# Counting edges for two nodes at a time in half the partitions, with a re-ordered prologue

**Profile.** One profiled execution on the slowest core, in us unless ns is written; L12 is line 12 of the kernel. 1 busy time (PEld: TensorE's weight loads), 2 busy tenths in 40 slices (PEclk: granted clock), 3 DMA queues, 4 the chain that ended last, 5 costly groups with the idle time before them and its releaser, 6 DMA issues.

```text
span 491.9 us, 14023 instructions
## 1 busy us (share of the span) xinstructions
PE 426.4 (87%) x5370; PEld 351.6 (71%) x5370; DVE 350.6 (71%) x941; ACT 302.1 (61%) x597; POOL 347.5 (71%) x340
## 2 busy tenths in 40 slices
PE   1005777799899999999999999999999999998995
PEld 1005535578688878887887788878887888887894
DVE  6994767797876877677777767777778678766611
ACT  8859874366875676466655755666567456664510
POOL 2647688777777877777777777777777777777700
PEclk9999958799999999999999999999999999999999
DMA  9876314456667676776776768767777686765211
GB/s 233 207 218 174 83 43 134 143 167 200 181 210 225 197 209 213 216 221 192 234 202 202 196 207 246 215 183 229 214 203 233 174 259 200 226 193 152 57 49 29
DMA packets 74555, 90.61 MB, mean 184 GB/s; under 512 B 7719, under 2 KB 69224, under 8 KB 74487
## 3 DMA queue, kind: packets, MB, share of 16 engines
q1 hardware_dynamic: 63767, 68.47, 46.2%
q0 software_dynamic: 10720, 21.20, 16.3%
HBM read 83.24 MB, written 6.40 MB: 182 GB/s over the span
## 4 chain that ended last, share of the span: by engine, by line
PE 68%; POOL 9%; DVE 8%; issue 5%; ACT 5%; DMA 3%; DVEq 1%; SPq 0%; ACTq 0%
PE bank L1203 27%; PE bank L1248 16%; PE bank L1164 10%; POOL gathered L550 8%; PE bank L1192 4%; PE bank L1222 2%; PE bank L1224 2%; PE bank L1179 2%; PE bank L1223 2%; ACT hx L625 2%; DVE hot L954 2%; ACT counts L695 2%; DMA counts<-in_dst,at_tile_i 1%; POOL counts L550 1%; PE bank L1129 1%
## 5 line engine op out<-in xcount | busy, mean ns | idle before, releaser
L550 POOL DMA_INDIRECT gathered<-h_dram,idx x300 | 314.7, 1049 | 92.4 <-issue 92.1
L695 ACT CAST counts<-bank 128x490 f16<-128x490 f32 x402 | 228.1, 575 | 97.6 <-PE bank L1248 87.5
L1203 PE MATMUL bank<-counts,h 128*128 128x240 f16 (+1 forms) x1666 | 223.9, 265 | 0.0
L1203 PEld LDWEIGHTS bank<-counts,h 128*128 128x128 f16 x1666 | 160.0, 97 | 14.8
L1248 PE MATMUL bank<-hot 128*128 128x245 f16 x804 | 157.7, 279 | 14.8 <-DVE hot L960 7.3
L954 DVE TENSOR_TENSOR hot<-key,iota_key 128x980 f16<-128x980 f16 x201 | 133.5, 664 | 34.1 <-PE bank L1248 31.9
L1248 PEld LDWEIGHTS bank<-hot 128*128 128x128 f16 x804 | 69.1, 101 | 48.2 <-issue 24.4
L960 DVE TENSOR_TENSOR hot<-lane,iota_lane 128x512 f16<-128x512 f16 x201 | 84.4, 420 | 0.0
L941 DVE TENSOR_TENSOR agg<-agg,bank 128x104 f32 x96 | 25.0, 261 | 64.1 <-PE bank L1192 52.8
L687 ACT COPY part<-bank 128x128 f32<-128x128 f32 x96 | 25.4, 265 | 66.8 <-PE bank L1164 46.0
L1164 PE MATMUL bank<-edge_rows,onehot 128*32 128x128 f32 x1662 | 61.6, 281 | 0.0
(11 more groups left out here) (140 smaller groups left out, 279.3 us busy)
## 6 DMA issues: line engine op xcount, KB each, us to landing
edge_rows<-in_edge_attr SPq DMA_DIRECT2D x69, 768.0 KB
gathered<-h_dram,idx POOLq DMA_INDIRECT x300
x_ring<-in_x SPq DMA_DIRECT2D x11, 256.0 KB
result<-x_ring SPq DMA_DIRECT2D x11, 256.0 KB, 2.5
hx<-in_x SPq DMA_DIRECT2D x6, 448.0 KB, 6.8
h_dram<-h SPq DMA_DIRECT2D x6, 448.0 KB
agg<-in_dst SPq DMA_DIRECT2D x1, 414.0 KB
gathered<-in_dst SPq DMA_DIRECT2D x1, 384.0 KB
```

The costliest lines, as they stand in the source:

```text
L550: pool.indirect_dma_start(out=dest, out_offset=None, in_=table, in_offset=bass.IndirectOffsetOnAxis(ap=index, axis=0)).then_inc(done, 16)
L695: nc.scalar.copy(counts[s % 2][:, :, 2 * GN * n:2 * GN * (n + 1)], cnt[t % 2][:, 0:2 * KEYW].rearrange("p (n a) -> p a n", a=TILES)).then_ ...
L1203: last = nc.tensor.matmul(sums[s % 2][:, 0:SB_SIZE[s] * GN], h16[:, n // 2, n % 2, :], counts[s % 2][:, n // 2, 0:SB_SIZE[s] * GN], start= ...
```

**Old kernel.**

| what | value |
|---|---|
| median of 3 runs | 491.38 us (491.24 to 496.51) |
| profiled execution: its time, its span | 493.72 us, 491.9 us |
| busy: TensorE matmul, VectorE, GpSimd, ScalarE | 426.4, 350.6, 347.5, 302.1 us |
| matmuls, weight loads | 5370, 5370 |
| TensorE matmul busy from 0 to 48 us, from 48 to 100 us, from 200 to 300 us | 8.0, 39.8, 98.3 us |
| waits of the gathers of `h`: on TensorE, on nothing shown ("issue") | 0.3 us, 93.0 us (302 times, longest 1.3) |

**Task.**

```python
h = relu(layernorm(x))                                   # 6250 x 128
agg_src  = segment_sum(h[src], dst, num_segments=6250)
agg_edge = segment_sum(edge_attr, dst, num_segments=6250)
out = x + relu(concatenate([h, agg_src, agg_edge], axis=1) @ W.T + b)
```

**Patch.** A unit of 4 nodes now has two windows of 64 edges, one for 2 nodes in partitions 0 to 63, one for the next 2 in partitions 64 to 127. Each window is counted by its own matmul over 64 partitions and 98 columns (49 tiles x 2 nodes), and the two go to two PSUM banks; four units make a batch, counted in every second tick. 256 batches of units take the place of 201 of groups, in 18 superblocks instead of 17, the first of 9 batches and the last of 7. The windows come from copies of `dst` and `src` with 64 entries ahead of them, made by DMA in the prologue. 45 batches of edges are counted and 24 gathered. The item sums have one PSUM bank instead of two, the counts three instead of two. The windows are searched in two halves, and the keys, lanes and turned weights of the prologue come in another order.

```diff
-    GN = 5
+    GN, UN, ROWS = 2, 4, P // 2
     KEYW = TILES * GN
     HB = 4
-    SBG = 48
-    GROUPS = 804
+    SBB = 15
+    BATCHES = 256
+    UNITS = BATCHES * HB
+    NSB = 18
+    SB_LAST = 7
+    SB_SIZE = [BATCHES - (NSB - 2) * SBB - SB_LAST] + [SBB] * (NSB - 2) + [SB_LAST]
-    COUNT_BATCHES = 44
+    PAIRS = 2 * BATCHES
+    COUNT_BATCHES = 45
...
+            pool.wait_ge(s_padded, 64)
             for c in range(GCH):
                 rest = int(c > 0)
+                pool.wait_ge(s_start, 1 if c < EARLY_CHUNKS else 2)
                 gather(win_d[:, c, :], from_dst, start_i[:, c:c + 1], s_wind[rest])
                 gather(win_s[:, c, :], from_src, start_i[:, c:c + 1], s_wins[rest])
-                if c == 0:
-                    pool.wait_ge(s_dst, 16)
-                    pool.tensor_copy(rows[0:FULL, :], rows_i[0:FULL, :]).then_inc(s_rowsf, 1)
+                if c == EARLY_CHUNKS - 1:
                     pool.wait_ge(s_src, 16)
                     pool.tensor_copy(srcs[0:GATHERS, :], srcs_i[0:GATHERS, :]).then_inc(s_srcf, 1)
...
# ScalarE
-                    nc.scalar.copy(counts[s % 2][:, :, 2 * GN * n:2 * GN * (n + 1)],
-                                   cnt[t % 2][:, 0:2 * KEYW].rearrange("p (n a) -> p a n", a=TILES)).then_inc(s_cntc, 1)
+                    to = counts[s % 2][:, :, BN * n:BN * (n + 1)].rearrange("p a (u h n) -> p a u h n", h=2, n=GN)
+                    nc.scalar.copy(to[:, :, :, half_, :], ring[t % 3][:, 0:HB * KEYW].rearrange("p (u n a) -> p a u n", n=GN, a=TILES)
+                                   ).then_inc(s_cntc, 1)
...
# TensorE
-                if t < PAIRS:
-                    m, q = divmod(t, 2)
+                if t < PAIRS and t % 2 == 0:
+                    m = t // 2
                     pe.wait_ge(s_hot, m + 1)
+                    if t == 2:
+                        pe.wait_ge(s_hTc, TURNED_EARLY)
                     if t >= 2:
                         pe.wait_ge(s_cntc, t - 1)
-                    for g in range(2):
-                        last = nc.tensor.matmul(cnt[t % 2][:, g * KEYW:(g + 1) * KEYW], hot[:, m % 2, q, KEYW:KEYW + P, g],
-                                                hot[:, m % 2, q, 0:KEYW, g], start=True, stop=True)
-                    last.then_inc(s_cnt, 1)
+                    for u in range(HB):
+                        for r in range(2):
+                            p0 = r * ROWS
+                            last = nc.tensor.matmul(ring[(t + r) % 3][:, u * KEYW:(u + 1) * KEYW],
+                                                    hot[p0:p0 + ROWS, m % 2, u // 2, KEYW:KEYW + P, u % 2],
+                                                    hot[p0:p0 + ROWS, m % 2, u // 2, 0:KEYW, u % 2], start=True, stop=True,
+                                                    tile_position=(p0, 0))
+                            if u == HB - 1:
+                                last.then_inc(s_cnt, 1)
```

More of the change, by code:

```diff
@@ L46, in build, with superblock @@
     TURN_AT = {2 * n: TURNED_EARLY + n for n in range(2 * CHUNKS - TURNED_EARLY)}
-    CLEAR_AT = {66: 0, 70: 1, 74: 2, 78: 3}
-    GN = 5
+    CLEAR_AT = {80: 0, 82: 1, 84: 2, 86: 3}
+    KEYS_AT = {24: (1, 0), 27: (1, 1), 30: (1, 2), 33: (1, 3), 39: (2, 0), 42: (2, 1), 45: (2, 2), 48: (2, 3)}
+    GN, UN, ROWS = 2, 4, P // 2
     KEYW = TILES * GN
     HB = 4
-    SBG = 48
-    SBN = SBG * GN
-    GROUPS = 804
-    NSB = -(-GROUPS // SBG)
-    SB_SIZE = [min(SBG, GROUPS - s * SBG) for s in range(NSB)]
-    GCH = -(-GROUPS // P)
+    BN = HB * UN
+    SBB = 15
+    SBN = SBB * BN
+    BATCHES = 256
[3 more added lines that the diff above has]
+    SB_SIZE = [BATCHES - (NSB - 2) * SBB - SB_LAST] + [SBB] * (NSB - 2) + [SB_LAST]
+    SB_BATCH = [sum(SB_SIZE[:s]) for s in range(NSB + 1)]
+    SB_NODE = [BN * n - GN for n in SB_BATCH]
+    GCH = -(-UNITS // P)
     GPAD = GCH * P
-    GMASK = GCH - 2
+    GMASK = GCH - 3
+    COPY = 1250
+    assert edges % COPY == 0
+    EARLY_CHUNKS = 4
     ROUNDS = [(0, 1), (1, GMASK), (GMASK, GCH)]
     assert GMASK - 1 <= 4
-    PAIRS = GROUPS // 2
-    SBP = SBG // 2
-    HOTS = GROUPS // HB
-    COUNT_BATCHES = 44
+    PAIRS = 2 * BATCHES
+    SB_END = [2 * n for n in SB_BATCH[1:]]
+    def superblock(t):
+        s = next(s for s in range(NSB) if t < SB_END[s])
+        return s, t // 2 - SB_BATCH[s]
+    COUNT_BATCHES = 45
     COUNTED = COUNT_BATCHES * BATCH
@@ L71, in build @@
     XR, GR = 2, 3
-    assert HB == 4 and GROUPS % HB == 0 and 2 * KEYW <= 512 and GPAD * GN <= nodes and GATHERS <= P
+    assert HB == 4 and HB * KEYW <= 512 and GPAD * UN <= nodes and GATHERS <= P and 0 < SB_SIZE[0] <= SBB
     FT = edges // P
@@ L96, in build @@
     LOW_STEP, HIGH_STEP, LOW_BACK = 90, 91, 48
-    LAST_TILE = (NSB - 1) * SBN // P
-    QUADS = [(q, min(q + 4, TILES)) for q in range(0, TILES, 4)]
-    QUADS = [part for q0, q1 in QUADS for part in ([(q0, LAST_TILE), (LAST_TILE, q1)] if q0 < LAST_TILE < q1 else [(q0, q1)])]
+    LAST_TILE, LAST_END = SB_NODE[NSB - 1] // P, -(-SB_NODE[NSB] // P)
+    CUTS = [*range(0, LAST_TILE, 4), LAST_TILE, *range(LAST_END, TILES - 1, 4), TILES - 1, TILES]
+    QUADS = list(zip(CUTS, CUTS[1:]))
+    assert all(0 < q1 - q0 <= 4 for q0, q1 in QUADS)
     NQ = len(QUADS)
-    FIRST_ITEM = SBP + 2
+    FIRST_ITEM = SB_END[0] + 2
     ITEM_AT = {}
     for g in range(GATHERS):
-        ITEM_AT[FIRST_ITEM + 2 + (PAIRS - FIRST_ITEM - 6) * g // (GATHERS - 1)] = ("g", COUNT_BATCHES + g)
+        ITEM_AT[FIRST_ITEM + 6 + (PAIRS - FIRST_ITEM - 9) * g // (GATHERS - 1)] = ("g", COUNT_BATCHES + g)
     low = [((i + 0.5) / COUNT_BATCHES, i) for i in range(COUNT_BATCHES)]
@@ L125, in build @@
     for s in range(NSB):
-        first = SBP * (s + 1) + 2
-        ticks = range(first, min(first + SBP - 3, PAIRS)) if s < NSB - 1 else range(PAIRS + 1, PAIRS + 3)
+        ticks = range(SB_END[s] + 2, min(SB_END[s + 1] - 1, PAIRS)) if s < NSB - 1 else range(PAIRS + 1, PAIRS + 7)
         for n, t in enumerate(ticks):
             SUM_AT[t] = (s, n * SUMS // len(ticks), (n + 1) * SUMS // len(ticks))
-        SUM_ADD_AT[min(SBP * (s + 2) + 1, PAIRS + 1) if s < NSB - 1 else PAIRS + 4] = s
+        SUM_ADD_AT[min(SB_END[s + 1] + 1, PAIRS + 1) if s < NSB - 1 else max(ticks) + 1] = s
     ITEM_ADD, SUM_ADD, n_add = {}, {}, 0
@@ L150, in needed @@
              if LOW_STEP * i - LOW_BACK < n1 and HIGH_STEP * i + LOW_BACK + W2 > n0]
-        return max(n + [SUM_ADD[s] for s in range(NSB) if s * SBN < n1 and min((s + 1) * SBN, GROUPS * GN) > n0])
+        return max(n + [SUM_ADD[s] for s in range(NSB) if SB_NODE[s] < n1 and SB_NODE[s + 1] > n0])
     def needed_edges(q):
@@ L172, in build @@
     TICKS = max(max(FINAL_AT) + 2, max(ITEM_AT) + 3)
-    AHEAD = max(SUM_AT)
-    assert FINALS[NQ - 1] == QUADS.index((LAST_TILE, LAST_TILE // 4 * 4 + 4)) and XL <= 3
+    AHEAD = PAIRS + 4
+    assert FINALS[NQ - 1] == QUADS.index((LAST_TILE, LAST_END)) and XL <= 4
     assert ADD_TICK[needed_edges(FINALS[NQ - 1])] < AHEAD
@@ L219, in build @@
         iota = sb("iota", [P, 512])
[L220 to L221 removed]
+        first_node_i = sb("first_node_i", [P, GCH, 2], I32)
+        first_node = sb("first_node", [P, GCH, 2])
+        no_node = sb("no_node", [P, 1], I32)
         stats = sb("stats", [P, CT, 6])
@@ L400, in x_for, with turned_bank @@
             return x_ring[:, r % XR, :, :], s_xa[r % XR], 16 * (r // XR + 1)
+        def turned_bank(k):
+            return [banks[0], banks[1], banks[3]][k % 3] if k < TURNED_EARLY - 1 else [banks[0], banks[3]][(k - TURNED_EARLY + 1) % 2]
         def final_bank(n):
-            return [cnt[0], made, cnt[1]][n - FIRST_LATE] if FIRST_LATE <= n < NQ else made
+            return [cnt[0], made, cnt[1], sums[NSB % 2]][n - FIRST_LATE] if FIRST_LATE <= n < NQ else made
         def node_tiles(a, t0, t1):
@@ L671, in _ @@
                 high_part(c)
+            float_lanes(0)
+            for k in range(2):
+                copy_turned_h(k)
+            copy_lanes(0, cnt[1], 0)
             copy_idx()
[L673 to L679, removed]
+            for k in range(2, TURNED_EARLY):
                 copy_turned_h(k)
@@ L686, in copy_item @@
                 rows_ = P if ITEMS[n][1] < FULL else W1
-                nc.scalar.copy(part[0:rows_, n % 2, :], sum1[n % 2][0:rows_, 0:P]).then_inc(s_i1c, 1)
+                nc.scalar.copy(part[0:rows_, n % 2, :], sum1[0:rows_, 0:P]).then_inc(s_i1c, 1)
             for t in range(TICKS):
                 if t < PAIRS:
-                    s, n = divmod(t, SBP)
-                    if n == 0 and s >= 2:
+                    s, n = superblock(t)
+                    half_, m = t % 2, t // 2
+                    if half_ == 0 and n == 0 and s >= 2:
                         act.wait_ge(s_sum, s - 1)
                     act.wait_ge(s_cnt, t + 1)
-                    nc.scalar.copy(counts[s % 2][:, :, 2 * GN * n:2 * GN * (n + 1)],
```

(154 more changed lines are left out.)

89 lines of the change are left out of this document (47 added, 42 removed).

**Effect.** New time over old: 1.0375, so slower.

The changed kernel takes 511.58 us (508.85 to 511.75, 4 runs) against 491.77 us for the kernel before in the same runs: 1.0375 times as long, 95% interval 1.0336 to 1.0414. The profiled execution took 511.59 us, its span is 509.7 us, 17.8 us more than before.

A forecast was written before the change was run, and what follows sets the result against it. TensorE and GpSimd were taken to bound the ticks together. GpSimd's last gather near 444 us, plus what follows (32 us before, some 4 less), gave 472 us, with TensorE level; forecast 473 us, between 463 and 492.

The forecast's parts named there:

- The step on TensorE: TensorE in the ticks: with cheaper counting and sums starting earlier, it would end some 20 us earlier, level with GpSimd.
- the one on GpSimd: GpSimd's gathers: one batch fewer saves 16 of 406 us, the last ends near 444 us; 472 us by GpSimd alone.
- the 60 us for the counting: Counting matmuls on TensorE: about 84 us before, 60 us after, between 43 us side by side and 85 us one after the other.
- strongest way to the other side: Counting on TensorE: 2,048 weight loads at 60 ns each make it 123 us; kernel about 520 us; slower by over 1%: 0.19.
- Other terms of TensorE: TensorE's work besides the counting: the extra superblock adds some 5 us.
- VectorE and ScalarE, forecast to hold nobody: VectorE loses about 34 us of one-hots and stops holding anybody; ScalarE's copies take 20 us more, off the path.
- The short first superblock: Start of TensorE's sums: the short first superblock lets them start about 6 us earlier.

**Why the prediction was wrong.**

The forecast was 473 us, faster; the kernel took 511.58 against 491.77 us. The step on TensorE failed; the one on GpSimd came out near its number, in part by luck.

**What failed: the 60 us for the counting.** The forecast put the counting matmuls at 84 us before and at 60 us after, between 43 us for pairs fully side by side and 85 us for one after the other, and mentioned that each burst sits between matmuls of another shape without giving that a price. The matmuls themselves are as cheap as hoped: the two row tiles of a pair (matmuls over 64 of the 128 partitions) start 3 ns apart, and a burst of eight, the counting of one batch, takes 157 ns from first start to last, 153 with the upper tiles left out. The price lies at its two ends. From a sum (a matmul of counts with `h`) to the first counting matmul pass 198 ns instead of the sums' 103, and from the last counting matmul to the next sum 135 ns, against 45 where the same four blocks of 98 columns are counted by whole matmuls. That is about 0.09 us to enter, in the four bursts of five that follow whole matmuls, and 0.09 us to leave: 256 x (0.8 x 0.095 + 0.09) = some 42 us. With its two ends the counting term, forecast at 60 us, measures 256 x (0.157 + 0.135 + 0.8 x 0.095) = some 94 us without waits; the same sum for the kernel before, 402 pairs of 113 ns inside and 110 to the next sum, gives 90. So the counting freed nothing, where 60 us would have freed 24.

**Main cause, and how far it is shown.** The changes of tile shape between sums and counting cost what the row tiles saved, and more. With one whole matmul in place of each pair the kernel took 480.97 us; with as many matmuls, loads and columns in half the partitions, as a row tile, 509.82 us (one run each). Of the 28.9 us between them, 24.8 lie in the stretch of steady counting, from the first eighth of the counting matmuls to the last. With four one-hot buffers, whole matmuls in place of the pairs took the kernel from 502.17 to 475.19 us, again 24.8 of it in that stretch, where TensorE was granted its full clock (2.4 GHz) in both runs. That is more than the 19.8 us by which the change is slower than the kernel before. It is less than the 42 us above, because with whole matmuls about half of the steps into the counting waited for ScalarE's copies instead: the gain came from the ways out, 209 times 0.09 us in the stretch.

The forecast's strongest way to the other side, 520 us by 2,048 weight loads of 60 ns each (a price that no row gave), lies near the measured time, but its mechanism is not the cause: 2,048 loads or 1,024 of them made 1.8 us.

The Trainium skill has the rule: TensorEngine Tiling (Array Packing), Tiling Modes, says that changing the tiling mode, not just the tile, drains TensorE. The traces agree, with 198 against 103 ns going in and 135 against 45 ns coming out.

**Other terms of TensorE.** One superblock more and 2% more nodes were put at 5 us. In the stretch of steady counting the sums took 24 us more, 161.3 to 185.3 us. About 15.5 of that is the longer step into the counting, waits included, 5 are 46 more sums at 102 ns, and 3 a pitch of 105 instead of 102 ns: the first sum behind a burst takes 113 ns until the next one, 102 with whole matmuls, so most of these 3 us are the shape's too. The placing of the items (the sums of a batch of edges put in their nodes' places) took 5.8 us more. Some 3 of that is counting that follows it (207 instead of 112 ns); with whole matmuls it still took 4.2 us more.

**VectorE and ScalarE, forecast to hold nobody: wrong.** VectorE was to lose 34 us of one-hots and lost 20, because the lanes' half of them rose by 22 us. One-hots still came late for some bursts: four buffers for them instead of two, made two batches ahead, took the changed kernel from 511.6 to 502.2 us, 4.3 us of it in the steady stretch. ScalarE's copies were put off the path; TensorE waited 10.1 us for them in 16 places, and with whole matmuls they set the start of 127 of the bursts in the two runs.

**GpSimd's term: near its number, in part by luck.** With one batch of 12 gathers less, the last full batch was to be gathered near 444 us, and it was at 445.6. But three things that the forecast didn't have nearly cancel: the gathers start 4.6 us later (57.85 instead of 53.26 us), they wait 11.3 us for TensorE in four places, and each takes 1.31 instead of 1.35 us with its usual gap, 12 us less in all. They start later because the gathers of the windows ahead of them end 2.6 us later and the wait behind those is 2.0 us longer; what that wait is for the profile doesn't show. With neither shape changes nor late one-hots the kernel took 475.19 us, near the 472 us that the forecast gave for GpSimd alone. There too two differences offset: the last full batch was gathered at 437.3 us, not 444, and what follows took 36 us, not 28. The runs with whole matmuls or half of the pairs count windows wrongly or not at all, so they price the parts; they are no version to use.

**The short first superblock: an early start that was lost again.** The sums were to start 6 us earlier, and the first did start at 69.8 instead of 74.6 us, though the counting began 3.1 us later (56.0 instead of 52.9). But the first eighth of the counting ended at 110.9 instead of 108.2 us; with four one-hot buffers it ended at 105.8.

**What stays open.** Two batches a burst should have won back near half of the price. With two one-hot buffers it took 508.1 us and with four 501.3, level with single bursts of four buffers (502.2). The counting and the sums did get 13.8 us shorter on TensorE; items and final products got 8.2 us longer and the start 4.0 us. Longer waits and 13.7 us more of TensorE at the lower clock (1.2 GHz) go with that; what share each has was not isolated.

**What to carry to other kernels.**

Before packing small matmuls into row tiles, count how often TensorE goes from one tile shape to another, and read the price from a place where the kernel does it already: here the step from whole matmuls to the items' 32-column tiles stood in the trace of before (about 200 ns instead of 103). Here a burst of eight short matmuls was too small to pay for both ends. By these prices longer runs of one shape would spread the ends over more matmuls, but they also need more inputs and PSUM banks at once, and bursts of twice the length gained nothing in the whole kernel. And where two engines are level, as TensorE and GpSimd were, taking work from one gives nothing if the other gets slower.

**What the runs showed of the hardware.**

- Two row tiles of 64 partitions run side by side at almost no cost: paired starts 3 ns apart (median), and 4 ns a burst for the second tiles. TensorE: Matmul & The Clock Gate in the Trainium skill, Part 3, Measured speedup vs the span model, gives about 4 ns of issue overhead for each further tile; the trace agrees.
- Whole matmuls of 98 columns, each with its own load of 128 x 128 weights in 16 bits, started 47 ns apart, so the loads set no slower pace than that.
- A matmul whose bank came free late started 143 to 145 ns after the end of ScalarE's copy, in 127 bursts of the two runs with whole matmuls.
